# A slot table filled by indirect DMA writes beside one-hot matmuls: 288 of 800 edge columns moved to GpSimd

### What is the reference?

```python
x = _layernorm(x + _L0_gnn_ref(x, edge_index, ...))   # attention, 8 heads, softmax over edges by dst
x = _layernorm(x + _L1_gnn_ref(x, edge_index, ...))   # two mean aggregations by dst
x = _layernorm(x + _L2_gnn_ref(x, edge_index, ...))   # attention sums by src, 8 heads, then one head
x = _layernorm(x + _L3_gnn_ref(x, edge_index, ...))   # attention, 4 heads, softmax over edges by dst
```

### What was edited?

The last 288 of the 800 columns leave the loop. For each of them GpSimd issues one indirect DMA that writes 125 records of 8 bytes (the two parts of the edge's code) from SBUF to a table in DRAM, at row lane x 832 + tile. The table is cleared by five DMAs at the start of the prologue. The loop now takes 16 columns a turn: 7 turns with seven counts each, 25 turns with the ranks of two blocks each. After the scatter the table is loaded into SBUF, over the place where the edge list lay, and the decode joins it to the sums with two bitwise ORs per half. The two halves of the decode share one pair of work tiles. The bound on the scores, with its all-reduce on GpSimd, moves from the end of the prologue to a place ahead of the loop.

```diff
-CB = 32
-LOOP_A, LOOP_B = 12, 13
+CB = 16
+LOOP_A, LOOP_B = 7, 25
+COUNTS = NB // LOOP_A
+SUMMED = CB * (LOOP_A + LOOP_B)
+EP = N_EDGES // EC
...
-def decode_slots(dve, settled, slots, high_i, low_i, ps_high, ps_low):
+def decode_slots(dve, settled, slots, high_i, low_i, ps_high, ps_low, more=None):
     dve.tensor_scalar(high_i, ps_high, 1.0, -1.0, ALU.max, ALU.add)
     settled(dve.tensor_copy(low_i, ps_low))
+    if more is not None:
+        dve.tensor_tensor(high_i, high_i, more[:, :, 0], ALU.bitwise_or)
+        settled(dve.tensor_tensor(low_i, low_i, more[:, :, 1], ALU.bitwise_or))
...
+                sp.wait_ge(m.zeroed, 1)
+                for start in range(0, 2 * WAYS[0].TILES, EC // 2):
+                    n = min(EC // 2, 2 * WAYS[0].TILES - start)
+                    sp.dma_start(m.scatter.rearrange("(p t) k -> p (t k)", p=P)[:, start:start + n],
+                                 zero[:].bitcast(I32)[:, 0:n]).then_inc(m.cleared, 16)
...
+                sp.wait_ge(m.ordered, 2)
+                sp.wait_ge(m.scattered, 16 * (EC - SUMMED))
+                sp.dma_start(scattered, m.scatter.rearrange("(p h t) k -> p h t k", p=P, h=2)).then_inc(m.scatter_in, 16)
...
                 pool.partition_all_reduce(top_all[:], top[:], P, RMAX).then_inc(m.from_pool, 1)
+                pool.wait_ge(m.cleared, 16 * -(-4 * WAYS[0].TILES // EC))
+                pool.sem_inc(m.pool_passed, 1)
+                pool.wait_ge(m.recorded, 1)
+                pool.sem_inc(m.pool_passed, 1)
+                for c in range(EC - SUMMED):
+                    pool.indirect_dma_start(
+                        m.scatter, bass.IndirectOffsetOnAxis(ap=record_rows[0:EP, c:c + 1], axis=0),
+                        records[0:EP, c, :], None).then_inc(m.scattered, 16)
...
+                    if way == 0:
+                        dve.tensor_copy(records[:, :, 0], work_i[1][:, SUMMED:EC])
+                        dve.tensor_copy(records[:, :, 1], work_i[0][:, SUMMED:EC])
...
+                def rows_of_records():
+                    tile, neg_lane = m.edge[0].tile[:, SUMMED:EC], m.edge[0].neg_lane[:, SUMMED:EC]
+                    dve.scalar_tensor_tensor(record_rows, neg_lane, -float(WAYS[0].TILES), tile, ALU.mult, ALU.add).then_inc(m.recorded, 1)
+                    dve.wait_ge(m.recorded, 1)
...
                 tiles_and_lanes(0)
+                rows_of_records()
                 tables_of_groups(0, ps_y[0], ps_x)
+                bound_scores()
...
                 def totals(i):
                     before = chain.value
-                    for j in range(4):
...
+                    for j in range(COUNTS):
...
+                        if j % 2 == 1:
+                            yield
...
                 def ranks(i):
-                    for k in range(2):
-                        yield from rank_two(1, 4 * i + 2 * k)
+                    yield from rank_two(1, 2 * i)
...
                 for h in range(2):
-                    decode_slots(dve, settled, slots[:, h, :, :], high_i[:, h, :], low_i[:, h, :],
-                                 sums[0][h][:, 0:HALF[0]], sums[1][h][:, 0:HALF[0]]).then_inc(m.slots_made, 1)
+                    dve.wait_ge(m.scatter_in, 16)
+                    settled(decode_slots(dve, settled, slots[:, h, :, :], high_i, low_i,
+                                         sums[0][h][:, 0:HALF[0]], sums[1][h][:, 0:HALF[0]], scattered[:, h, :, :]))
+                    dve.memset(m.mark[:], 0.0).then_inc(m.slots_made, 1)
```

More of the change, by code:

```diff
@@ L353, in prologue @@
         col_i = sb("col_i", [P, 1], I32)
-        ends = [spare.take([EC], I32) for k in range(2)]
+        ends_home = spare.take([2 * WAYS[0].TILES], I32)
+        ends = [ends_home[:, k * EC:(k + 1) * EC] for k in range(2)]
         work_i = [spare.take([EC], I32) for k in range(3)]
@@ L381, in prologue @@
         near = sb("near", [P, 2, 4, P], BF16)
-        high_i = spare.take([2, HALF[0]], I32)
-        low_i = spare.take([2, HALF[0]], I32)
+        high_i = spare.take([HALF[0]], I32)
+        low_i = spare.take([HALF[0]], I32)
         slots = spare.take([2, HALF[0], 2], I32)
+        scattered = ends_home.rearrange("p (h t k) -> p h t k", h=2, k=2)
+        records = spare.take([EC - SUMMED, 2], I32)
+        record_rows = spare.take([EC - SUMMED], I32)
         dummies = [(spare.take([w]), feat, heads, score) for w, feat, heads, score in (
@@ L670, in tiles_and_lanes, with bound_scores @@
                     dve.wait_ge(m.placed, way + 1)
+                def rows_of_records():
+                    tile, neg_lane = m.edge[0].tile[:, SUMMED:EC], m.edge[0].neg_lane[:, SUMMED:EC]
+                    dve.scalar_tensor_tensor(record_rows, neg_lane, -float(WAYS[0].TILES), tile, ALU.mult, ALU.add).then_inc(m.recorded, 1)
+                    dve.wait_ge(m.recorded, 1)
+                def bound_scores():
+                    dve.wait_ge(m.p0_taken, NN)
+                    dve.tensor_reduce(top[:], m.sall[0][:].rearrange("p b h -> p h b"), AX_X, ALU.max).then_inc(m.for_pool, 1)
+                    dve.wait_ge(m.from_pool, 1)
+                    settled(dve.tensor_tensor(both[:], top_all[:, 0:8], top_all[:, 8:16], ALU.add))
+                    settled(dve.tensor_reduce(one[:, 0:1], both[:], AX_X, ALU.max))
+                    settled(dve.scalar_tensor_tensor(one[:, 1:2], one[:, 0:1], SLOPE, one[:, 0:1], ALU.mult, ALU.max))
+                    settled(dve.tensor_scalar(m.neg_bound[:], one[:, 1:2], -1.0, None, ALU.mult))
                 def columns(i, between):
@@ L684, in _ @@
                 dve.memset(m.zero16[:], 0.0)
-                dve.memset(zero[:], 0.0)
+                dve.memset(zero[:], 0.0).then_inc(m.zeroed, 1)
                 dve.memset(first[:], 0.0)
@@ L711, in total_body @@
                         step(count_members(0, 4 * i + j, j))
-                turns(dve, LOOP_A, total_body)
+                turns(dve, NB // 4, total_body)
                 chain.settle()
                 dve.wait_ge(m.vec_step, chain.value)
-                for b in range(4 * LOOP_A, NB):
+                for b in range(NB // 4 * 4, NB):
                     settled(count_members(0, b, b % 4))
@@ L738, in totals @@
                     before = chain.value
-                    for j in range(4):
[L740 to L743, removed]
+                    for j in range(COUNTS):
+                        last_use = before + j - 3 if j >= 4 else before - (COUNTS - 1 - max(k for k in range(j, COUNTS, 4)))
+                        if j >= 4 or not is_first(i):
+                            dve.wait_ge(m.vec_step, last_use)
+                        step(dve.tensor_scalar(junk[j % 4][:], blk[1][:], m.iota_row[:, bass.ds(COUNTS * i + j, 1)], 0.0,
+                                               ALU.is_equal, ALU.add, accum_out=total[1][:, bass.ds(COUNTS * i + j, 1)]))
+                        if j % 2 == 1:
+                            yield
                 def with_totals(i):
@@ L753, in _ @@
                 dve.wait_ge(m.vec_step, chain.value)
-                for b in range(4 * LOOP_A, NB):
-                    settled(count_members(1, b, b % 4))
                 dve.memset(m.mark[:], 0.0).then_inc(m.counted, 1)
@@ L789, in prologue @@
     m.at["pool"] += 1
-    m.at["cols"] += CGROUPS
+    m.at["cols"] += SUMMED // CG
     m.at["summed_cols"] += 1
@@ L2595, in build @@
         m.meta = [dram(f"slots_by_{k}", (P * W.TILES, 2), I32) for k, W in zip(("dst", "src"), WAYS)]
+        m.scatter = dram("scattered_by_dst", (P * WAYS[0].TILES, 2), I32)
         m.nodes = [dram(f"nodes_by_{k}", (P * W.TILES,), BF16) for k, W in zip(("dst", "src"), WAYS)]
@@ L2698, in build @@
         m.apart_from = 0
+        m.zeroed = sem("zeroed")
+        m.cleared = sem("cleared")
+        m.recorded = sem("recorded")
+        m.scattered = sem("scattered")
+        m.scatter_in = sem("scatter_in")
         m.turned_built = sem("turned_built")
```

### Where does the old version spend its time?

One profiled execution on the slowest core, in us unless ns is written; L12 is line 12 of the kernel. 1 busy time (PEld: TensorE's weight loads), 2 busy tenths in 40 slices (PEclk: granted clock), 3 DMA queues, 4 the chain that ended last, 5 costly groups with the idle time before them and its releaser, 6 DMA issues. The chain is left out here.

```text
span 8553.5 us, 149057 instructions
## 1 busy us (share of the span) xinstructions
PE 6322.4 (74%) x30117; PEld 4058.8 (47%) x30118; DVE 6168.9 (72%) x16891; ACT 4033.4 (47%) x11281; POOL 5121.9 (60%) x5097
## 2 busy tenths in 40 slices
PE   3799788786577785788885878878467666577786
PEld 2344455554355553555552334434355555455554
DVE  9679777676677774777775888888556665578887
ACT  1689544443556562555551434444244454344443
POOL 0000477772477774777772766667377777477775
PEclk6899777777899997999997988998777777677676
DMA  2000355554344444444444766667455556455555
GB/s 73 0 0 0 94 134 135 134 135 81 93 117 116 117 112 90 112 126 132 116 120 112 206 187 189 191 191 191 92 139 149 148 147 131 103 140 146 135 146 109
DMA packets 709652, 1046.25 MB, mean 122 GB/s; under 512 B 293740, under 2 KB 509804, under 8 KB 708844
## 3 DMA queue, kind: packets, MB, share of 16 engines
q0 software_dynamic: 272384, 792.16, 36.1%
q1 hardware_dynamic: 436460, 245.33, 11.3%
HBM read 968.81 MB, written 68.16 MB: 121 GB/s over the span
## 5 line engine op out<-in xcount | busy, mean ns | idle before, releaser
L944 POOL DMA_INDIRECT rows<-table,slots x5088 | 5119.6, 1006 | 2347.0 <-issue 1462.6
L1055 PE MATMUL ps_sum<-rows,onehot 128*128 128x256 f32 (+3 forms) x10176 | 3662.2, 510 | 797.1 <-DVE acc L1168 287.8
L1055 PEld LDWEIGHTS ps_sum<-rows,onehot 128*128 128x128 f32 x10176 | 2204.5, 230 | 1740.5 <-issue 900.0
L1168 DVE TENSOR_TENSOR acc<-acc,ps_sum 128x256 f32 (+3 forms) x4208 | 1878.9, 447 | 933.6 <-PE ps_sum L1055 414.7
L1034 PE MATMUL ps_own<-sall,turned 128*128 x7776 | 581.9, 172 | 622.3 <-DVE turned L1127 613.9
L1034 PEld LDWEIGHTS ps_own<-sall,turned 128*128 128x128 bf16 x7776 | 474.1, 99 | 1026.0 <-issue 924.7
L984 ACT ACTIVATE apart<-iota_row,slots 128x128 f32<-128x128 f32 x2544 | 807.6, 388 | 52.7 <-DMA slots<-slots_by_dst 27.9
L970 ACT ACTIVATE raw<-score 128x32 f32<-128x32 f32 (+1 forms) x440 | 96.5, 219 | 1459.7 <-DVE score L1145 1459.6
L279 PE MATMUL ps_part_half<-tiles_half,lanes_half 128*128 128x440 f16 x3200 | 698.5, 364 | 55.2 <-DVE tiles_half L162 53.1
L170 ACT ACTIVATE dist_half<-iota_row,neg_lane_by_src 128x128 f32<-128x128 f32 x1600 | 510.8, 390 | 440.3 <-PE ps_part_half L279 399.7
L1158 DVE TENSOR_TENSOR rows<-rows 128x256 f32<-128x256 f32 x1664 | 695.3, 418 | 5.9 <-issue 3.8
(11 more groups left out here) (334 smaller groups left out, 5875.6 us busy)
## 6 DMA issues: line engine op xcount, KB each, us to landing
rows<-table,slots POOLq DMA_INDIRECT x5088
near<-nodes_by_src SPq DMA_DIRECT2D x440, 128.0 KB
near<-nodes_by_dst SPq DMA_DIRECT2D x416, 128.0 KB
acc<-table SPq DMA_DIRECT2D x147, 128.0 KB
slots<-slots_by_dst SPq DMA_DIRECT2D x832, 4.0 KB
table<-rows_sage_out SPq DMA_DIRECT2D x49, 260.0 KB
x<-acc SPq DMA_DIRECT2D x98, 128.0 KB
acc<-x SPq DMA_DIRECT2D x98, 128.0 KB
```

The lines of the kernel that those rows point to most:

```text
L944: pool.indirect_dma_start(rows[:, u % R, j, :], None, T, bass.IndirectOffsetOnAxis(ap=slots[:, u % S, j, 0:1], axis=0)).then_inc(m.gathere ...
L1055: last = pe.matmul(ps_sum[(GC * u + q) % SUMS][:, 0:summed_cols], onehot[:, u % RO, G * q + j, :], rows[:, u % R, G * q + j, 0:summed_cols ...
L1168: dve.tensor_tensor(place, place, ps_sum[(GC * u + q) % SUMS][:, 0:summed_cols].rearrange("p (b w) -> p b w", b=1), ALU.add).then_inc(m.ad ...
```

### How long did it take before?

| | before |
|---|---|
| median of three runs | 8569.7 us |
| profiled execution | 8555.34 us, span 8553.5 us |
| TensorE busy | 6322.4 us (74%) |
| VectorE busy | 6168.9 us (72%) |
| ScalarE busy | 4033.4 us (47%) |
| GpSimd busy | 5121.9 us (60%) |
| mean granted clock of TensorE | 0.831 |
| matmuls of the column loop (L533) | 597.8 us, 3200 records |
| one-hots of tiles (L162, prologue) | 293.8 us, 800 |
| lane one-hots (L170 and L174, prologue) | 255.3 + 329.4 us |

### What was expected?

TensorE and VectorE were taken to bound the second column loop, with the scatter done slightly earlier. Removing 72 groups saves 226 us, about 16 given back: 8570 - 210 = 8360 us, range 8335 to 8415.

### What happened to the run time?

The kernel now needs 1.8% less time.

The kernel with the change takes 8418.0 us (median of four runs, 8408.0 to 8425.5), the kernel before 8571.6 us beside it: a ratio of 0.982 (95% interval 0.9803 to 0.9837), 154 us less. The profiled execution took 8412.1 us with a span of 8409.9 us.

What follows compares the result with a forecast made beforehand.

Steps and rivals of the forecast that it cites:

- 288 of them need 369 to 403 us: Prologue, GpSimd: the 288 scatter DMAs beside the loop take 369 to 403 us, ending near 640 to 675 us.
- The forecast's price per DMA: Prologue scatter: 1.28 us per indirect DMA from a gather stretch, 1.40 us from gathers beside tile building on VectorE.
- The loop ends near 690 us: Prologue column loop: with 226 us removed and about 16 given back it ends near 690 us, a little after the scatter.
- 128 groups at 3.14 us and 12 more: Remaining column loop: 128 groups are 402 us; counts add about 7 us, half-length turns maybe 5 us.
- the 226 us saved: Column loop: 72 of 200 four-column groups go, 72 x 3.14 = 226 us, if the scatter stays beside the loop.
- the 16 given back: Prologue: about 16 of the 226 us are lost again, after terms for counts, shorter turns, loop start and joining.
- The 72 groups taken away: Column loop: 72 of the 200 groups of four columns are removed, at 3.14 us each 226 us.
- 4 forecast: Column loop's start: about 4 us later because the score bound stands ahead of it; the same time goes at the end.
- 3 forecast: Decode after the loop: joining the two halves adds about 3 us of integer work.
- The forecast's way to a slower kernel: Scatter: 8-byte writes dearer than gathers; beyond 2.25 us each it ends after 910 us, 2.5 gives about 8640; slower 0.05.

### Why the prediction of 8360 us came out low

The kernel took 8418 us, 58 us more than predicted and 3 us above the range of 8335 to 8415. It was forecast as faster by about 210 us and became faster by 154 us. **The main cause: the scatter, not the column loop, set the end of the prologue**, the part that builds the slot table. It ran for 482 us, until 747.4 us, while the loop had its sums closed at 708.6 us; VectorE then sat idle for 45.6 us until the scattered table was in. By the forecast the first gather behind the prologue would have come near 719 us (929.2 - 210); it came at 774.4 us, which is 55 of the 58 us. Moving 16 columns back from the scatter to the loop made the loop end 14.2 us later and the first gather 23.4 us earlier (ratio to the kernel before 0.9783 instead of 0.982).

**The step that failed: "288 of them need 369 to 403 us", ending at 640 to 675 us.** The 288 DMAs took 482 us. The forecast's price per DMA, 1.28 to 1.40 us, was read from gathers in another stage; 1.68 us came. Two things differ:

- *The number of rows.* The gathers had 128 rows, the scatter has 125. With nothing beside it a scatter DMA of 125 rows occupied GpSimd for 1.19 us; 128 rows took 0.96 us, 112 rows 0.94, 64 rows 0.90, and a gather of 128 rows of 8 bytes 0.94. With the 0.30 us between two DMAs that is 1.49 us each instead of 1.25, 69 us over 288. With pauses of about 2 us at seven places, 14 us more, the scatter held back until after the loop took 444 us, still far over the 403.
- *What VectorE runs meanwhile.* Beside the loop the scatter took 482 us, 38 more. Where a DMA met a prefix scan, with which VectorE makes the ranks of edges inside the loop, it took 1.53 us in the mean (94 DMAs), where it met the one-hots of tiles that VectorE builds for TensorE, but no scan, 1.23 us (131), where it met nothing 1.19 us (25); these means come from laying the scatter's records over VectorE's in the timeline. With the ranks made after the decode instead, the scatter fell from 482 to 454 us. The gather stretches behind the 1.28 and 1.40 us have tile one-hots but none of these scans of 1.88 us, which run in the prologue alone.

One meeting, in the timeline of the kernel after:

```profile
373.97 1.26 POOL L467 DMA_INDIRECT scattered_by_dst<-acc  x1 [0.30 <-issue]
375.33 1.87 DVE L681 TENSOR_TENSOR_SCAN count_p<-member_p,first_p,zero_p 128x800 f32<-128x800 bf16 x1
375.54 2.65 POOL L467 DMA_INDIRECT scattered_by_dst<-acc  x1 [0.31 <-issue]
378.50 1.27 POOL L467 DMA_INDIRECT scattered_by_dst<-acc  x1 [0.30 <-issue]
```

The DMA that starts 0.21 us into the scan ends at 378.19 us, 0.99 us after the scan has ended at 377.20: it waits for the scan rather than sharing with it. So did all 50 that began inside a scan, 0.21 to 1.46 us into it: they ended 0.99 to 1.02 us after the scan and took 1.76 us in the mean. The 44 that were under way when a scan began took 1.27 us, and the scan ran on beside them. The Trainium skill, "SBUF — State Buffer", section "Who interferes with whom", says that VectorE and GpSimd share a pair of SBUF ports as an exclusive lock, and that a VectorE instruction with two SBUF inputs contends with a GpSimd instruction that reads SBUF. The scan reads two SBUF tensors (the members and the zeros) and the DMA its row numbers, and the 50 agree with that; the 44 show that a DMA under way did not keep a scan from running. The masked copies, which take their data from PSUM, left a DMA at 1.19 us.

The gathers of the kernel before wait in the same way, for a shorter instruction:

```profile
2572.37 0.69 DVE L1110 TENSOR_TENSOR onehot<-iota_row,slots 128x512 f32<-128x512 f32 x1
2572.42 1.47 POOL L944 DMA_INDIRECT rows<-table,slots  x1 [0.31 <-issue]
```

From 2499 to 2700 us, 17 of them began inside such a one-hot of two SBUF inputs and ended 0.81 to 0.91 us after it; the mean over all was still 0.97 us.

The two costs do not add up. With 128 rows and all else as changed, the DMAs' own time fell by about 66 us, but the time lost to VectorE rose from 38 to 86 us (84 DMAs that met a scan took 1.84 us in the mean, the 49 that began inside one 2.39), and the scatter ended only 29 us earlier, at 718.4 us. The shorter DMAs waited longer for the scans.

**"The loop ends near 690 us": 19 us too early.** It ended at 708.6 us, because no term was set for what GpSimd does to VectorE. With the scatter held back the loop took 417 us, close to the 414 or so forecast (128 groups at 3.14 us and 12 more); beside the scatter it took 441 us. The tile one-hots went from 428 to 474 ns each, 512 of them 24 us, in a loop where VectorE was already full. By itself this cost nothing in the end, since the scatter ended later still. The 690 us does not follow from the forecast's own terms: from the loop's new start they give 268 + 414 = 682 us, from its old end less the 226 us saved and plus the 16 given back 697 us. The two differ because the loop before took 643 us, not the 628 of 200 groups at 3.14.

**What held.** The 72 groups taken away were worth what was forecast where nothing ran beside the loop: it took 417 us in place of 643, 226 us less. Beside the scatter 24 us of that were lost, and the sums closed 198.8 us earlier. The loop's start moved by 3.7 us, mostly for the score bound that now stands ahead of it (4 forecast), and the two decodes together took 2.4 us more (3 forecast). The forecast's way to a slower kernel, small writes dearer to the DMA than gathers, named a dearer DMA but not why: it asked for 2.25 us each and 1.68 came, and a gather of 8 bytes took GpSimd 0.94 us like one of a whole row. (At 2.5 us each its own working gives about 8650 us, not the 8640 stated.) The forecast also left the time after the scatter out of its sum, because the scatter was to be done by then: 5.9 us from the end of the last DMA on GpSimd to the decode, most of it the load of the table.

### What carries over to other kernels?

When work moves to an idle engine, compute its end from its own price beside the neighbours that it will have, and set that end against the path that is left; here 272 scattered columns, with which both ends met near 723 us, beat 288. A price read from another stage is a price for that shape and for those neighbours: look at the row count, and at which VectorE instructions run beside GpSimd's DMAs in either stage. The forecast left 15 to 50 us between the ends of the scatter and of the loop; the three missing rows of a DMA alone were worth 69 us.

### What did the runs show of the hardware?

- An indirect DMA of 125 rows cost GpSimd 1.19 us where 128 rows cost 0.96 us. The Trainium skill, "Perfetto Trace Analysis", section "DMA Instruction — SWDGE (GPSIMD)", says that the profiled time of such a DMA ends when its descriptors are written, not when its data have moved; the trace agrees in so far as GpSimd was done with a DMA after 1.27 us (median) and it landed 2.6 us (median) after it was issued. The DMA engines' part changed too: from 300 to 700 us 236 DMAs of 125 rows moved 0.51 MB in 7520 packets and took 7.3% of the engines' time, from 300 to 680 us 233 of 128 rows 0.25 MB in 7421 packets and 1.6%:

```profile
q0 software_dynamic: 7520, 0.51, 7.3%
```

```profile
q0 software_dynamic: 7421, 0.25, 1.6%
```

- Among the 288 scatter DMAs, written out one after the other in the program, GpSimd paused for 2.25 to 2.42 us, not 0.30, after every 39. Held back until VectorE was idle, it paused in the same way, 2.30 to 2.40 us at 746.1, 806.3 and 866.4 us, so VectorE is not the cause. With 128 rows there were two pauses instead of seven, after every 113 DMAs:

```profile
431.53 1.02 POOL L468 DMA_INDIRECT scattered_by_dst<-acc  x1 [2.97 <-issue]
...
628.48 2.98 POOL L468 DMA_INDIRECT scattered_by_dst<-acc  x1 [2.98 <-issue]
```

  The gathers of the edge phases, which run in loops, show none over 0.31 us among 157 in a row from 2499 to 2700 us of the kernel before. What causes the pauses was not tried.
- Which of VectorE and GpSimd paid differed with the row count. With DMAs of 125 rows and 1.19 us VectorE's tile one-hots were slowed from 428 ns (GpSimd idle) to 474 ns and GpSimd lost 38 us; with DMAs of 128 rows and 0.96 us they took 433 ns, the loop ended at 685.4 us, as if alone (684.3 us with the scatter held back), and GpSimd lost 86 us. What sets the share was not tried.
